# Attention, gating scans and feed-forward in one kernel: sigma of keys and queries read from the PSUM bank

## The diff under test

From step 1 on, sigma takes the raw projection out of the PSUM bank in place of the SBUF copy; step 0 stays as it was. ScalarE's copies stay, since the scores need them. As the bank now has one more reader, TensorE's next projection into it waits for VectorE's sigma (v_sk, v_sq) and no longer for ScalarE's first pass of exp_kq (a_km, a_qm): q of half j waits for sigma k of half j, and v of the next step for sigma q.

```diff
@@ v_part
                     if n == 1:
                         w.wait_ge(v_v, half + 1)
                     else:
-                        w.wait_ge(a_qm, 2 * (n - 1) + half + 1)
+                        w.wait_ge(v_sq, 2 * (n - 1) + half + 1)
@@ kq_part
                     if kind == "q":
-                        w.wait_ge(a_km, 2 * n + j + 1)
+                        w.wait_ge(v_sk, 2 * n + j + 1)
@@ TensorE, last step
                 else:
-                    w.wait_ge(a_qm, 2 * n + 2)
+                    w.wait_ge(v_sq, 2 * n + 2)
                     up(0, 0, "1", G[0])
@@ sigma
                 src, dst = (kT, sk) if kind == "k" else (qT, sq)
+                raw = src[:, j, :] if n == 0 else G[j][:, :]
...
-                e.scalar_tensor_tensor(dst[:, j, :], src[:, j, :], 1.0, etmp[j][:, :], ALU.add,
+                e.scalar_tensor_tensor(dst[:, j, :], raw, 1.0, etmp[j][:, :], ALU.add,
                                        ALU.max).then_inc(v_sk if kind == "k" else v_sq, 1)
```

## The computation

```python
q = (x @ Wq).reshape(Bsz, seq, H, DK).transpose(0, 2, 1, 3)   # k and v likewise
def step(carry, seg):
    mem, z = carry
    qq, kk, vv = seg
    sigma_q = jax.nn.elu(qq) + 1.0
    scores = jnp.einsum('bhsk,bhtk->bhst', qq, kk) / scale
    ...
    att_mem = sigma_q @ mem / (sigma_q @ z)
    sigma_k = jax.nn.elu(kk) + 1.0
    delta = vv - sigma_k @ mem / (sigma_k @ z)
    mem_new = mem + jnp.einsum('bhsk,bhsv->bhkv', sigma_k, delta)
    ...
```

## Baseline

| | |
|---|---|
| median of 3 executions | 1896.7 us (1891.13 to 1897.77) |
| the profiled execution's own time | 1896.74 us |
| its span in the trace | 1894.9 us |
| granted TensorE clock, mean | 0.952 |
| PE busy | 1642.8 us (87%) |
| DVE busy | 1270.0 us (67%) |
| ACT busy | 770.1 us (41%) |
| POOL busy | 946.6 us (50%) |
| 100 to 1300 us (attention): PE / DVE busy | 1039.72 / 987.34 us of 1200 |

### Profiler output for the unedited kernel

The page is one execution under the profiler, slowest core; times in us unless marked ns, Lnnn a source line. Parts: engine busy times, 40 slices in busy tenths (PEclk is TensorE's granted clock), DMA queues, the critical chain, the costliest instruction groups (busy, mean ns, idle before and its releaser), DMA issues.

```text
span 1894.9 us, 27539 instructions
## 1 busy us (share of the span) xinstructions
PE 1642.8 (87%) x9696; PEld 1447.8 (76%) x9696; DVE 1270.0 (67%) x2672; ACT 770.1 (41%) x1699; POOL 946.6 (50%) x722
## 2 busy tenths in 40 slices
PE   1489979988898997997899888886889999999999
PEld 0478868877887887897888777775768888888887
DVE  8699989989997698997997756555233333333333
ACT  2355635635544654663553554455311111111111
POOL 6466584586465477648458233543433233333321
PEclk9689989998999998999999899998989999999999
DMA  3132232233233233223214233333540001000002
GB/s 103 56 98 73 79 112 90 79 117 119 71 111 96 73 99 124 90 90 122 79 60 148 95 119 109 101 122 103 168 144 23 23 23 34 23 17 28 12 1 89
DMA packets 92490, 157.48 MB, mean 83 GB/s; under 512 B 9745, under 2 KB 26561, under 8 KB 91713
## 3 DMA queue, kind: packets, MB, share of 16 engines
q1 hardware_dynamic: 73776, 128.45, 21.0%
q10 hardware_dynamic: 18576, 27.27, 4.9%
HBM read 138.89 MB, written 16.79 MB: 82 GB/s over the span
## 4 chain that ended last, share of the span: by engine, by line
PE 47%; DVE 33%; issue 8%; DMA 4%; ACT 3%; POOL 2%; SPq 0%; DVEq 0%; ACTq 0%; POOLq 0%
PE psG L338 7%; PE psG L339 7%; PE psG L340 7%; PE psX L338 3%; PE psX L339 3%; PE psX L340 3%; DVE DBK L725 3%; DVE S L785 2%; DMA HA<-in_w 2%; DVE sk L850 2%; DVE NBK L686 2%; PE psY L338 2%; PE psY L340 2%; PE psY L339 2%; PE psZ L340 2%
## 5 line engine op out<-in xcount | busy, mean ns | idle before, releaser
L1374 POOL TENSOR_TENSOR wl<-stage,wh 128x512 fp32r<-128x512 f32 x368 | 539.8, 1486 | 387.1 <-ACT wh L1031 378.0
L338 PE MATMUL psG<-yh,wh 128*128 128x512 f32 x632 | 263.1, 416 | 16.4 <-DVE xb L860 14.1
L339 PE MATMUL psG<-yl,wh 128*128 128x512 f32 x632 | 253.2, 401 | 0.0
L340 PE MATMUL psG<-yh,wl 128*128 128x512 f32 x632 | 253.0, 400 | 0.0
L1445 POOL TENSOR_TENSOR hl<-sg,hh 128x512 fp32r<-128x512 f32 x64 | 82.5, 1291 | 330.0 <-ACT hh L1227 330.0
L1031 ACT ACTIVATE wh<-stage 128x512 fp32r<-128x512 f32 x258 | 151.7, 622 | 171.1 <-DMA stage<-in_wo 60.8
L338 PE MATMUL psG<-wh,yh 128*128 128x256 f32 x512 | 158.4, 309 | 49.3 <-POOL yl L1409 49.1
L338 PEld LDWEIGHTS psG<-yh,wh 128*128 128x128 f32 x632 | 123.5, 195 | 40.4 <-ACT wh L1031 8.5
L338 PE MATMUL psG<-ah,wh 128*128 128x256 f32 x512 | 148.2, 289 | 4.2 <-ACT wh L1031 2.4
L339 PE MATMUL psG<-wl,yh 128*128 128x256 f32 x512 | 150.7, 294 | 0.0
L340 PE MATMUL psG<-wh,yl 128*128 128x256 f32 x512 | 150.7, 294 | 0.0
(11 more groups left out here) (185 smaller groups left out, 4478.1 us busy)
## 6 DMA issues: line engine op xcount, KB each, us to landing
stage<-in_wo SPq DMA_DIRECT2D x128, 256.0 KB, 2.7
stage<-in_wv SPq DMA_DIRECT2D x64, 256.0 KB, 2.6
stage<-in_wk SPq DMA_DIRECT2D x64, 256.0 KB, 2.6
stage<-in_wq SPq DMA_DIRECT2D x64, 256.0 KB, 3.0
stage<-in_w SPq DMA_DIRECT2D x32, 256.0 KB, 2.6
kx<-in_fT ACTq DMA_DIRECT2D x30, 256.0 KB, 3.1
omb<-beta_s ACTq DMA_DIRECT2D x32, 128.0 KB, 3.1
bet<-beta_s ACTq DMA_DIRECT2D x32, 128.0 KB, 2.9
```

Source lines behind the costliest of these rows:

```text
L338: e.matmul(out, lh, rh, start=first, stop=False, skip_group_check=check)
L339: e.matmul(out, lh, rl, start=False, stop=False, skip_group_check=check)
L340: return e.matmul(out, ll, rh, start=False, stop=last, skip_group_check=check)
L1374: e.tensor_tensor(lo, raw, hi, ALU.subtract).then_inc(p_wl, 1)
```

## On the chip

The kernel now needs 1.6% more time.

| | before | after |
|---|---|---|
| median | 1897.24 us (4 executions) | 1927.31 us (1925.13 to 1928.68, 4 executions) |
| ratio, 95% interval | | 1.0163 [1.0140, 1.0187] |
| span of the profiled execution | 1894.9 us | 1926.1 us |
| DVE busy | 1270.0 us | 1228.0 us |
| POOL busy | 946.6 us | 928.6 us |

The change made the kernel 30 us slower, though VectorE has 42 us less to do. The granted TensorE clock was 0.952 before and 0.959 after in the mean, so a lower clock is not behind it. The groups of VectorE of the changed kernel, 100 to 1400 us, answer to the earlier trace rows: both sigmas now cost what a pass with one PSUM operand cost there, and sigma k fell from 1211 to 683 ns.

A forecast was written before the change was run, and what follows sets the result against it. TensorE and VectorE were both taken as nearly full, neither alone setting the time. With the faster sigmas counted, 24 ordinary steps add 1.0 us each, +24 us, the start of v nearly nothing and bursts zero: 1920 us, range 1893 to 1943 us.

The forecast's parts named there:

- Sigma k falls from 1211 to about 672 ns: VectorE's sigma of keys: one operand in PSUM shortens each of 62 passes, taking 33 us of work off VectorE.
- The second half of the q projection waits for sigma k of half 1: End of an ordinary step: maxima come later, 1.0 us lost in each of 24 steps, +24 us, faster sigmas counted.
- The wait at the start of v: Start of a step: v waits for sigma q, which only moves TensorE's idle time forward, at a cost of nearly nothing.
- Bursts: Steps with the output projection: the change was taken to add or save nothing there, zero us.
- The other side: VectorE's background work covers most new waits, about half of 33 us comes through: 1880 us; faster by over 0.5% given 0.2.

## Looking back

### Why the direction was right, and which step was wrong

The forecast was 1920 us (1893 to 1943), slower; measured were 1927.31 us, +30 us.

The main cause: each PSUM bank is now held until VectorE's sigma has read it, which puts that sigma between TensorE's products, and the price of these two holds, 54 us, is more than the 22 us that the shorter sigma brings. With the shorter sigma of keys alone and no hold the kernel took 1871.5 us against 1893.7 us (ratio 0.9877). With the hold of the key bank added (the next projection, q, waits for sigma k) it took 1913.3 us (1.0101), so this hold costs 42 us. With the hold of the query bank as well (v of the next step waits for sigma q), which is the changed kernel at 1.0163, it costs another 12 us. With both holds and no shorter sigma it took 1978.7 us (1.0449).

- **Sigma k falls from 1211 to about 672 ns, 33 us of VectorE.** Right: 683 ns. No mean was hidden in it, all 62 passes took 678 to 693 ns.
- **The second half of the q projection waits for sigma k of half 1; with two parts of q, the transposes and the scores behind it, an ordinary step grows by 1.0 us, 24 us in 24 steps, the shorter sigma counted.** Right in its place and nearly in its size: with sigma k alone reading the bank, and only that bank held, the 24 ordinary steps went from 749.2 to 771.9 us, 0.95 us each, and VectorE's wait ahead of the maxima (its first pass over the scores) from 30.4 to 87.1 us. That the size agrees is in part luck: one step had given 1.5 to 1.8 us, and 1.0 was chosen below it for what background work would hide. The distance from the end of that sigma to the maxima was forecast as 4.9 us (2.63 for two parts of q and 2.25 behind them) and read as 4.7 us. The very step on which the forecast was worked out did not grow, but took 29.9 us in place of 31.8: the wait at its end grew by 2.9 us, but its two sigmas of keys were 1.7 us shorter together, VectorE's wait for the second memory update fell from 2.91 to 0.95 us, and other passes came out up to 1.1 us shorter or longer. Only the sum over steps shows the size. Placing that one sigma before VectorE's last recall work, with both holds kept, brought the whole to 1899.1 us, 0.14% above the kernel before. So much of the loss hangs on how late the reader stands in VectorE's list, though not all of the holds' price: 28 us remain against the shorter sigma without holds.
- **The wait at the start of v only moves idle time forward, at a cost of nearly nothing.** Wrong; this is the step that failed. With only sigma q reading the bank, and only that bank held, the kernel took 1919.8 us against 1893.7 us, 26 us more, and it is 12 us more on top of the key bank's hold. The step was judged by one instance, in which TensorE sat idle for 3.09 us a little later. Even there the forecast's own sum put the recall at 510.7 us where it had come at 510.26; 0.4 us in each of 31 steps would be some 14 us (an estimate from that one step), and it was taken for nothing. Over all steps TensorE's new wait was 52.7 us with the query bank alone held, and its old wait for the memory sums gave back only 26. Before the change TensorE could run the v products ahead of VectorE; now they begin behind the maxima and sigma q, and the memory update behind them reaches VectorE late: its waits for that update and for the recall were 62.8 us in place of 43.9, and the first recall came 8.85 us behind the first maxima in the mean of the ordinary steps, in place of 7.78. Where VectorE itself was late, waiting for a DMA, TensorE could do nothing: one step grew from 30.2 to 39.0 us.
- **Bursts (the steps with the output projection) at zero.** Right for the whole change, 461.1 to 460.6 us over seven, but as a difference of two terms and by luck: with the shorter sigma alone, or with the key bank alone read and held, they were 6 us shorter, and with the query bank alone 5 us longer.
- **The other side: the waits stay covered and half of the 33 us comes through, 1880 us.** Without holds two thirds came through. The waits were not covered.

The total came out near the forecast in part because misses cancel: a term left at zero measured 12 us, while the key bank's part was 19.6 us where 24 was forecast.

What no run settles is why the two parts overlap: read and held alone, the key bank costs 19.6 us and the query bank 26.2, together 30. Both delay the same two engines in the same step, and the view of waits shows the maxima's wait at 82 us with both holds against 87 with the key hold alone; a run that undoes the query hold in some steps only was not made. Nor was the kernel before run with that sigma moved forward and no hold, so what the move brings by itself stays open.

### What to carry to other kernels

Reading PSUM instead of a copy shortened a VectorE pass here (1211 to 683 ns) and lengthened the life of the bank: ask what the next writer of the bank does, and where the reader stands in its engine's list, before counting the pass. Here the same reads with the same holds cost 30 us or 3 us, by the place of one sigma in VectorE's list. A wait that one step's slack seems to absorb should be summed over all steps, the odd ones too (a DMA wait ahead of the reader), since an engine that could run ahead before no longer can.

### What the runs showed of the hardware

Sigma k and sigma q are the same instruction on the same shapes, yet in the kernel before, the first took 1190 ns in the median and the second 683. The views of the two lines in that kernel (duration min/median/max in ns) and in the changed one:

```profile
L850 DVE SCALAR_TENSOR_TENSOR sk<-kT,etmp x64: 681/1190/1745, 86.1 to 1287.8; 128x512 f32<-128x512 f32 x64
L850 DVE SCALAR_TENSOR_TENSOR sq<-qT,etmp x64: 677/683/1029, 96.5 to 1309.4; 128x512 f32<-128x512 f32 x64
```

```profile
L851 DVE SCALAR_TENSOR_TENSOR sk<-psG,etmp x62: 678/681/693, 114.7 to 1320.0; 128x512 f32<-128x512 f32 x62
```

In the timeline of the kernel before, 60 of the 64 passes of sigma k overlap an instruction of GpSimd, and 52 of these took over 0.8 us; the four others took 0.69 us at most. Of sigma q 55 of 64 overlap none, and all of those took 0.69 us. In the changed kernel 59 of the 62 passes of sigma k with one operand in PSUM overlap one as well, and none was stretched. The Trainium skill, "SBUF — State Buffer", section "Who interferes with whom", says that a VectorE instruction with two SBUF inputs contends with a GpSimd instruction that reads SBUF, and one with at most one SBUF input, outside the 2-port modes, does not; the durations above agree with it, 1190 ns against 681 in the median.
